# Values of two cross-attention layers as three products of rounded high and low parts

## What was changed

The f32 product of each half of a value piece becomes three products of fp32r parts: high ctx by high weights, low ctx by high weights, high ctx by low weights. The high part is the value rounded on writing to an fp32r tile, the low part is the difference. GpSimd makes both parts of `ctxT` once. For each value piece ScalarE copies the two halves of the weights to the high parts (`act_high`) and GpSimd subtracts (`low_part`), 128x512 each. There is one new buffer for the weights' parts, and pieces 7, 11 and 15 use L0's q and k parts, so a piece's high parts wait for an earlier piece's products. `l3_q` and `l3_den` move into `work`, which makes room for the new tiles.

```diff
--- before.py
+++ after.py
@@ -107,6 +107,8 @@
         self.cT = sb("ctxT", KC, P)
         self.hT = sb("hT", KC, P)
         self.hn = sb("normalised", D)
+        self.cT_parts = sb("ctxT_parts", 2, KC, P, dtype=F32R)
+        self.w_parts = sb("value_weights_parts", 2, 2, 512, dtype=F32R)
         self.masks = sb("masks", 5, P)
         self.st = sb("stats", 512)
 
@@ -136,10 +138,10 @@
         self.l2_cx = sb("l2_contextT", 2, D)
         self.gT = self.work[:, 7168:8192].rearrange("p (f t) -> p f t", f=8)
         self.l3_k = [sb(f"l3_masked_keysT{i}", KC, 2, P) for i in range(2)]
-        self.l3_q = sb("l3_queriesT", KC, P)
+        self.l3_q = self.work[:, 0:KC * P].rearrange("p (c t) -> p c t", c=KC)
         self.l3_v = [sb(f"l3_values{i}", 16 * 32 + 16) for i in range(2)]
         self.l3_ones = sb("l3_ones_between_zeros", 48)
-        self.l3_den = sb("l3_denominators_inverse", 2, P)
+        self.l3_den = self.work[:, 256:512].rearrange("p (m t) -> p m t", m=2)
 
         self.bank = {n: ctx.enter_context(nc.psum_tensor(n, [P, 512], F32)) for n in (
             "scores0", "scores1", "probsT0", "probsT1", "context", "output", "project", "filler")}
@@ -951,6 +953,9 @@
         self.full, self.k, self.v = s("l2_keys_values_in_bank"), s("l2_keys_ready"), s("l2_values_ready")
         self.learnt, self.rows = s("l2_learnt_keys_ready"), s("l2_value_rows_ready")
         self.early_full, self.early_k = s("l2_early_keys_in_bank"), s("l2_early_keys_ready")
+        self.first_half = s("l2_values_half_in_bank")
+        self.ctx_high, self.ctx_low = s("ctxT_high_ready"), s("ctxT_low_ready")
+        self.high, self.low = s("l2_value_weights_high_ready"), s("l2_value_weights_low_ready")
         for n in range(self.PIECES):
             g.release[self.name(n)] = (self.full, n + 1)
 
@@ -998,13 +1003,55 @@
         bank = g.bank[self.bank(n)]
         for half in halves:
             if kind:
-                mm = e.matmul(bank[:, :], g.cT[:, half, :], w[:, half, :], start=half == 0, stop=half == 1)
+                e.wait_ge(self.low, 2 * (n // 2) + half + 1)
+                if n == 1 and half == 0:
+                    e.wait_ge(self.ctx_low, 1)
+                high, low = self.weight_parts(n, half)
+                for j, (c, w) in enumerate(((0, high), (1, high), (0, low))):
+                    mm = e.matmul(bank[:, :], g.cT_parts[:, c, half, :], w, start=half == 0 and j == 0,
+                                  stop=half == 1 and j == 2)
+                if half == 0:
+                    mm.then_inc(self.first_half, 1)
             else:
                 for h in (2 * half, 2 * half + 1):
                     if (n, h) != (self.EARLY, 0):
                         mm = self.keys(e, n, h, bank)
         if 1 in halves:
             mm.then_inc(self.full, 1)
+
+    def weight_parts(self, n, half):
+        g = self.g
+        if n % 4 == 3 and n > 3:
+            parts = (g.l0_q_parts, g.l0_k_parts)[half][:, :, :, :].rearrange("p a b n -> p a (b n)")
+            return parts[:, 0, :], parts[:, 1, :]
+        return g.w_parts[:, half, 0, :], g.w_parts[:, half, 1, :]
+
+    def act_high(self, e, n):
+        g = self.g
+        for half in range(2):
+            g.wait_weights(e, self.name(n))
+            if n == 7:
+                e.wait_ge(self.l0.s_full, NPAIR)
+            elif n > 1:
+                before = n - 2 if n < 7 else n - 4
+                e.wait_ge(*((self.full, before + 1) if half else (self.first_half, before // 2 + 1)))
+            e.activation(self.weight_parts(n, half)[0], g.weights(self.name(n))[:, 512 * half:512 * half + 512],
+                         ACT.Copy).then_inc(self.high, 1)
+
+    def low_part(self, e, n):
+        g = self.g
+        for half in range(2):
+            e.wait_ge(self.high, 2 * (n // 2) + half + 1)
+            high, low = self.weight_parts(n, half)
+            e.tensor_tensor(low, g.weights(self.name(n))[:, 512 * half:512 * half + 512], high, ALU.subtract)\
+                .then_inc(self.low, 1)
+
+    def pool_ctx_parts(self, e):
+        g = self.g
+        e.wait_ge(self.loads.cT, 16)
+        e.tensor_copy(g.cT_parts[:, 0], g.cT[:, :, :]).then_inc(self.ctx_high, 1)
+        e.wait_ge(self.ctx_high, 1)
+        e.tensor_tensor(g.cT_parts[:, 1], g.cT[:, :, :], g.cT_parts[:, 0], ALU.subtract).then_inc(self.ctx_low, 1)
 
     def act(self, e, n):
         g = self.g
@@ -1613,6 +1660,7 @@
 
 K1_STEP = 5
 L0_PIECES = {6: [0], 7: [1], 8: [2]}
+VALUE_PARTS = {5: 1, 7: 3}
 
 
 
@@ -1733,8 +1781,12 @@
                 l0.act_step(e, n)
                 if n == K1_STEP:
                     l1.act_keys(e)
+                if n in VALUE_PARTS:
+                    kv.act_high(e, VALUE_PARTS[n])
                 for p in L0_PIECES.get(n, []):
                     kv.act(e, p)
+            kv.act_high(e, 5)
+            kv.act_high(e, 7)
             kv.act(e, 4)
             l1.act_queries(e)
             l1.act_exp(e, 0)
@@ -1743,6 +1795,7 @@
             kv.act(e, 6)
             l1.act_exp(e, 2)
             l1.act_exp(e, 3)
+            kv.act_high(e, 9)
             l1.act_probs(e, 2)
             l1.act_exp(e, 4)
             l1.act_exp(e, 5)
@@ -1750,11 +1803,13 @@
             l1.act_probs(e, 4)
             l1.act_exp(e, 6)
             l1.act_exp(e, 7)
+            kv.act_high(e, 11)
             l1.act_probs(e, 6)
             l1.act_probs(e, 7)
             l1.act_context(e, 0)
             l1.act_contextT(e)
             kv.act(e, 10)
+            kv.act_high(e, 13)
             l1.act_context(e, 1)
             kv.act(e, 12)
             for i in range(2):
@@ -1766,6 +1821,8 @@
                 cross[i].act_first(e)
                 for n in range(cross[i].STEPS):
                     cross[i].act_step(e, n)
+                    if i == 0 and n == 4:
+                        kv.act_high(e, 15)
             g.load_table(e, ACT.Gelu)
             last[1].act_keys(e)
             norm_m2.act(e)
@@ -1863,22 +1920,31 @@
                     kv.pool_keys(e, 0)
                     for i in range(2):
                         cross[i].pool_first(e)
+                if n == 3:
+                    kv.pool_ctx_parts(e)
                 if n == K1_STEP:
                     l1.pool_keys(e)
+                    kv.low_part(e, 1)
                 if n >= 6:
                     kv.pool_rows(e, n - 6)
+            kv.low_part(e, 3)
             kv.pool_load_rows(e)
+            kv.low_part(e, 5)
             l0.pool_norm(e)
+            kv.low_part(e, 7)
             kv.pool_keys(e, 1)
             kv.pool_rows(e, 2)
             kv.pool_rows(e, 3)
             l1.pool_shift(e, 1)
             l1.pool_shift(e, 3)
+            kv.low_part(e, 9)
             l1.pool_shift(e, 5)
             kv.pool_rows(e, 4)
             l1.pool_shift(e, 7)
+            kv.low_part(e, 11)
             for n in range(5, 8):
                 kv.pool_rows(e, n)
+            kv.low_part(e, 13)
             for i in range(2):
                 last[i].pool_mask(e)
             e.wait_ge(loads.rows, 16)
@@ -1887,6 +1953,8 @@
                 norms[i].pool_rstd(e)
                 for n in range(cross[i].STEPS):
                     cross[i].pool_step(e, n)
+                    if i == 0 and n == 4:
+                        kv.low_part(e, 15)
             norm_m2.pool_rstd(e)
             for norm, layer in zip(norms3, last):
                 norm.pool_rstd(e)
```

## The program it belongs to

```python
def _cross_attention(q_in, kv_in, wq, bq, wk, bk, wv, bv, wo, bo, bias_k, bias_v):
    b, q_len, _ = q_in.shape
    t = kv_in.shape[1]
    qh = (q_in @ wq + bq).reshape(b, q_len, H, K)      # H = 16, K = 128
    kh = (kv_in @ wk + bk).reshape(b, t, H, K)
    vh = (kv_in @ wv + bv).reshape(b, t, H, K)         # kv_in is ctx in both
    kh = jnp.concatenate([kh, jnp.broadcast_to(bias_k, (b, 1, H, K))], axis=1)
    vh = jnp.concatenate([vh, jnp.broadcast_to(bias_v, (b, 1, H, K))], axis=1)
    ...
```

## Where the time went without the edit

| | before |
|---|---|
| time, median of 3 runs | 210.46 us (210.35 to 211.75) |
| the profiled execution's own time | 211.82 us |
| its span, slowest core | 209.9 us (cores 207.6 to 209.9) |
| PE busy | 200.1 us, 95% of the span |
| DVE busy | 112.4 us, 54% |
| ACT busy | 104.1 us, 50% |
| POOL busy | 45.3 us, 22% |
| mean granted TensorE clock | 0.986 on die 0, 0.996 on die 1 |
| chain that ended last | PE 63%, DVE 10%, issue 8%, ACT 7%, DMA 5%, POOL 3% |

### Profiler output for the unedited kernel

How to read it: one execution, slowest core, us unless ns; L and a number is a source line. 1 busy time by engine, 2 the same in 40 slices (tenths; PEclk the granted TensorE clock), 3 DMA queues, 4 the chain that set the end, 5 groups by cost and what they waited for, 6 DMA issues and landing times.

```text
span 209.9 us, 4138 instructions; the slowest of 8 cores (207.6 to 209.9 us)
## 1 busy us (share of the span) xinstructions
PE 200.1 (95%) x1478; PEld 159.6 (76%) x1478; DVE 112.4 (54%) x367; ACT 104.1 (50%) x340; POOL 45.3 (22%) x66
## 2 busy tenths in 40 slices
PE   7999999999999998999999999999999999899894
PEld 7967877688676666677899887998879866666693
DVE  0358777674754578626443345333450479689600
ACT  2146643455621349842585514865628078039350
POOL 3011101426420823832032201231110120110100
PEclk9999888999999999999999999999999999999999
DMA  6999998999995999957800005999910000000000
GB/s 172 249 317 331 334 331 276 327 265 282 348 333 216 260 277 345 310 190 208 240 0 0 3 0 151 318 296 331 333 74 3 2 3 0 0 3 0 3 0 25
DMA packets 10243, 37.55 MB, mean 179 GB/s; under 512 B 1392, under 2 KB 1904, under 8 KB 9584
## 3 DMA queue, kind: packets, MB, share of 16 engines
q1 hardware_dynamic: 9936, 35.20, 53.9%
q0 software_dynamic: 288, 2.10, 2.8%
HBM read 37.16 MB, written 0.13 MB: 178 GB/s over the span
## 4 chain that ended last, share of the span: by engine, by line
PE 63%; DVE 10%; issue 8%; ACT 7%; DMA 5%; POOL 3%; SPq 1%; POOLq 0%; DVEq 0%; ACTq 0%
PE output L1144 6%; DMA rows_and_weight_ring<-in_l_qk 5%; PE project L327 5%; PE project L1100 4%; PE filler L1100 3%; PE output L1288 3%; PE filler L976 3%; PE filler L337 3%; ACT work L461 3%; PE context L378 3%; PE scores L1112 3%; PE scores L350 2%; PE probsT L364 2%; PE context L1131 2%; PE project L1001 2%
## 5 line engine op out<-in xcount | busy, mean ns | idle before, releaser
L461 ACT ACTIVATE work<-scores,stats 128x256 f32<-128x256 f32 x32 | 14.9, 476 | 16.2 <-DVE stats L508 16.2
L1144 PE MATMUL output<-rows_and_weight_ring,l_contextT 128*128 128x256 f32 x64 | 16.6, 385 | 0.5 <-DVE l_contextT L1227 0.3
L538 POOL TENSOR_TENSOR work<-work,stats 128x512 f32<-128x512 f32 x8 | 8.3, 1039 | 39.4 <-DVE stats L525 39.4
L1197 ACT ACTIVATE work<-scores,stats 128x129 f32<-128x129 f32 x32 | 11.5, 364 | 10.4 <-DVE stats L1215 10.4
L976 PEld LDWEIGHTS filler<-ctxT,rows_and_weight_ring 128*128 128x128 f32 x124 | 15.0, 192 | 1.9 <-issue 1.7
L327 PEld LDWEIGHTS project<-rows_and_weight_ring 128*128 128x128 f32 x104 | 13.7, 209 | 2.7 <-issue 1.6
L976 PE MATMUL filler<-ctxT,rows_and_weight_ring 128*128 128x128 f32 x124 | 15.7, 277 | 0.0
L1245 POOL TENSOR_TENSOR work<-work,stats 128x256 f32<-128x256 f32 x14 | 8.6, 611 | 32.7 <-DVE stats L1219 32.7
L327 PE MATMUL project<-rows_and_weight_ring 128*128 128x128 f32 x104 | 14.2, 294 | 0.3 <-DMA rows_and_weight_ring<-in_l_qk 0.3
L602 POOL TENSOR_TENSOR stats<-stats,minus_half 128x1 f32<-128x1 f32 x7 | 3.8, 546 | 47.3 <-DVE stats L598 47.3
L1500 ACT ACTIVATE masked_scores<-masked_scores,stats 128x128 f32<-128x128 f32 x32 | 10.4, 390 | 4.9 <-DVE stats L1557 4.7
(11 more groups left out here) (265 smaller groups left out, 488.3 us busy)
## 6 DMA issues: line engine op xcount, KB each, us to landing
rows_and_weight_ring<-in_l_v SPq DMA_DIRECT2D x12, 512.0 KB, 17.9
rows_and_weight_ring<-in_l_qk SPq DMA_DIRECT2D x8, 512.0 KB, 12.9
rows_and_weight_ring<-in_l_k SPq DMA_DIRECT2D x8, 512.0 KB, 23.3
rows_and_weight_ring<-in_l_q SPq DMA_DIRECT2D x8, 512.0 KB, 8.5
rows_and_weight_ring<-in_l_o SPq DMA_DIRECT2D x8, 512.0 KB, 6.3
rows_and_weight_ring<-in_l_m SPq DMA_DIRECT2D x8, 512.0 KB, 12.2
l_value_rows<-in_l_rows SPq DMA_DIRECT2D x2, 1024.0 KB, 21.7
work<-in_l_rows POOLq DMA_DIRECT2D x2, 1024.0 KB, 13.1
```

Source lines behind the costliest of these rows:

```text
L461: a = e.activation(self.E[:, n % 3, h, i, :], self.S(h)[:, i, :], ACT.Exp, bias=self.nm[:, n % 3, h, i:i + 1], accum_out=self.sums[:, n % ...
L538: e.tensor_tensor(probs, probs, self.rc[:, n % 3, h, :].unsqueeze(2).broadcast_to([P, 2, D]), ALU.mult)\
L1144: mm = e.matmul(g.bank["output"][:, 0:D], self.pair(g.l2_cx[:, n % 2, :])[:, h, :], w[:, 2 * at + h, :], start=False, stop=n == NPAIR - 1 ...
L1197: a = e.activation(g.l2_E[:, n % 3, h, :], g.bank[f"scores{n % 2}"][:, h * (P + 1):(h + 1) * (P + 1)], ACT.Exp, bias=self.nm[:, n % 3, h:h ...
```

## A guess before measuring

The prediction took a chain of waits mostly through TensorE, leaving it at GpSimd's two normalisation roots, as the bound. Sum: 210.5 + 4.3 - 0.6 = 214.2 us, range 211.6 to 216.6 us.

## On the chip

Run time went up by 3.6%.

The changed kernel took 218.68 us in the median against 211.05 us for the kernel before on the same chip, a ratio of 1.0357 (95% interval 1.0312 to 1.0402): 7.6 us slower. The forecast was 214.2 us with a range up to 216.6 us. In some executions the cores of one die run at a lower granted clock and take longer, as in one of the changed kernel's four at 232.48 us; it is in the 218.68 us (218.59 us without it), while the ratio and the medians of the experiments leave such executions out.

The account below looks back on a forecast made before the run.

Parts of the forecast that it names:

- The pair of piece 5 ahead of the first layer's reciprocal root: GpSimd's queue between its DMA issues and the root at 70.41 us: +2.5 us less 0.4 saved by piece 3, +2.1 us.
- the two roots: GpSimd's normalisation roots at 70.41 us (first layer's end) and 96.22 us (second layer), where the chain leaves TensorE.
- The second layer's root late by 3 to 5 us: GpSimd's root of 96.22 us, found by walking its queue to come some 3 to 5 us late; 4.3 in the sum.
- five pairs, 12.5 us: GpSimd subtractions for pieces 5 to 13, against 12.6 us of idle time up to 96 us; not every gap can be filled.
- this order: GpSimd's queue up to 96 us: shifts, ScalarE's high parts and a load come in order, so some gaps stay unfilled; no size.
- 0.6 us given back behind the root: After the root of 96.22 us, half of piece 13 and piece 15 save 0.6 us on TensorE.
- 0.22 us for each half: TensorE's value pieces: three rounded products at about 0.215 us each replace one f32 product of 0.86 us, saving 0.22 us.
- Piece 15's parts beside the cross attentions' steps: Piece 15's parts should fit beside layer 2's steps; no time added in the sum.
- The other side: GpSimd's subtractions near 0.6 us all hide, TensorE's 1.7 us saving remains: 208.8 us; chance of faster by over 1% 0.07.

## Afterwards

### Why the prediction was wrong in size

The direction was right and the main cause too: GpSimd's subtractions cost the time. With them left out and everything else kept, the kernel took 1.000 times the kernel before (0.9962 to 1.0038), against 1.0357 for the whole change. They cost it by standing in GpSimd's in-order queue ahead of results that the other engines wait for. The predicted 214.2 us missed 218.68 us, and the range ended at 216.6 us. Times with a plus sign are counted from the start of GpSimd's two DMA issues at the end of the first layer, and "full-clock cores" are those that lost nothing to a lower clock behind that point.

- **The pair of piece 5 ahead of the first layer's reciprocal root, forecast +2.1 us.** The forecast was 2.5 us for the pair, less 0.4 us that cheaper products had saved ahead of it. Measured: 2.26 us from GpSimd's DMA issues on, and 0.32 us saved ahead of them (6.58 instead of 6.90 us from the first layer's context product at 60 us to the DMA issues), so 1.9 us. The size was right; the reason was half of it. With the root moved ahead of the pair, the second layer's queries started 0.1 us earlier only, since TensorE's piece 5 stands ahead of them and waits for the same pair.
- **The value rows behind two pairs, not forecast.** The forecast let the chain of waits leave TensorE at the two roots only. It also leaves it between them: in the kernel before, at 76.79 us, it runs through GpSimd's first shift of the second layer's scores. The value rows hold up a PSUM bank for which TensorE waited 0.67 us, so that the delay grew from 2.26 us at the root to 2.97 us at the first shift. With piece 5 alone put back the root was on time, but that shift was still 0.72 us late, and TensorE's next key piece, which starts 5.70 us after the DMA issues in the kernel before, started at 7.47 us.
- **The second layer's root late by 3 to 5 us, 4.3 in the sum.** This is the step that failed. The root came 6.0 us late on full-clock cores (+27.18 to +33.21 us). The forecast set five pairs, 12.5 us, against 12.6 us of GpSimd's idle time behind the first root, although piece 5's pair stands ahead of it; with 4.3 us of loss, about 8 us of the pairs had to disappear in idle time. A subtraction took 1.07 us, not 1.25, so the five pairs cost less (10.7 us), and yet the root came later, because only 4.7 us disappeared: between the two roots four pairs took 8.4 us and the idle time fell from 12.6 to 7.9 us. Of what was left, 3.4 us (5.0 on a core at the lower clock) stood ahead of piece 9's pair and 2.2 us ahead of piece 11's, behind high parts that ScalarE made last in its own full queue. With the copies left out the root came 1.8 us earlier, though each subtraction was then slower. The prediction named this order and gave it no size.
- **The clock, absent from the sum.** TensorE's new waits, 1.52 us and less, were followed on four of eight cores by a stretch at 1.2 GHz (granted clock 0.55 from 78.2 to 82 us), 1.6 us more each. In the profile of the kernel before no core had it in that stretch, and without the subtractions all eight cores kept the full clock from 60 to 100 us; with f32 products and all parts made, five cores came 1.6 us late. The slowest core sets the time.
- **0.6 us given back behind the root, 0.22 us for each half.** Three products took 0.70 us, not 0.64, so a half gives 0.16 us. Behind the root 0.1 us came back. With the f32 products put back and every wait kept, the end was 0.2 us later: that is all that the products bring here. Without the subtractions, what piece 13 gains is taken by its copies on ScalarE, which stand ahead of a context that TensorE waits for (1.29 against 1.03 us for the product).
- **Piece 15's parts beside the cross attentions' steps, forecast as free.** Right: 113.5 us from the second root to the end, 113.6 before.
- **The other side: subtractions at 0.6 us, all hidden, 208.8 us.** They took 1.07 us, and without any subtraction at all the kernel was no faster than before.

Sum on a full-clock core: +6.0 at the second root, -0.1 behind it, 5.9 us. With 1.6 us for the lower clock on the slowest core it is 7.5 us, against 7.6 us measured and 3.7 us forecast: 1.7 us of the miss is at the second root, 0.5 us behind it, 1.6 us the clock. The sum leaves out when a core reaches this stretch; in the profiles the slowest core's DMA issues start at 68.53 us in the changed kernel and at 69.13 us before, so that the spans differ by 6.9 us only (216.8 against 209.9 us). Putting pieces 9, 11 and 13 back alone took 2.5 us off the end, piece 5 alone 2.4 us. The remaining 1.0 us is assigned to piece 7's pair ahead of the value rows by subtraction only; no run put piece 7 alone back.

What stays open is the clock: why half the cores lose it and half don't at the same waits, and why it costs so unevenly. With the root moved ahead three cores had a lower clock from 70 to 76 us and lost nothing by the second root, while one core in each of two other runs (without the copies; with pieces 9, 11 and 13 put back) lost 3.2 us. One core of the kernel without subtractions reached its second root 1.0 us late at full clock: GpSimd waited 2.80 us there for the load of value rows (0.52 us on the core beside it), and the shift of scores behind it came late to ScalarE.

### What to carry to other kernels

An engine that is 22% busy is not free: what counts is which of its results others wait for, and an operation put ahead of them can cost its full length. Piece 5's pair, 2.1 us long, cost 2.4 us at the end; the three pairs of pieces 9, 11 and 13, 6.4 us together, cost 2.5 us, since part of them lay in idle time. When a new operation needs the product of another engine, add up the idle time that it causes in its own queue too; a chain from ScalarE to GpSimd to TensorE in three in-order queues left GpSimd idle for 5.6 us here. And weigh that against what it buys: 0.16 us on the half of a piece, for 1.07 us of GpSimd and 0.53 us of ScalarE.

### What the hardware showed that was not expected

- VectorE's operation of 128x2 took 2.56 us beside GpSimd's pair of subtractions and 0.17 us without it, while its products from PSUM (two of 128x128) kept their 0.73 us. The Trainium skill, page "SBUF — State Buffer", section "Who interferes with whom", says that VectorE and GpSimd share a port pair under an exclusive lock, that `tensor_scalar` can enter a two-port mode that needs the pair, and that whoever issues first keeps it for the whole instruction while the other is blocked. The trace agrees on the blocking (2.56 us) but not on the order: VectorE's record began 0.4 us ahead of the first subtraction's, and it sat out both. In which mode the operation ran no run shows. VectorE's whole busy time rose by 1.6 us only (112.4 to 114.0 us), so there is no sign that more of its work was slowed. By the queues it cost nothing here, since the root was in line behind the same pair.
- GpSimd's subtraction of 128x512 took 1.07 us with an f32 and an fp32r input (2.14 for two) and 1.25 us with two f32 inputs (2.50 for two). Piece 3's pair was slower both times, 2.58 and 2.96 us, and the cause stays open.
- Three fp32r products of 128x512 took 0.70 us, 0.23 us each, where one f32 product, which the profile shows as two records, took 0.86 us.
